# One Trainium2 core, gated cross-attention and two experts: one-row shifts, Newton steps moved to GpSimd, the row mean taken out on ScalarE, row statistics taken in the expert stage

## The chip, the cores and the metric

The kernel runs on one core of a Trainium2 chip. The time is the device time of one execution in microseconds (us), lower is better. Every profile here is of one execution on that core, and the names of engines are PE (TensorE), DVE (VectorE), ACT (ScalarE), POOL (GpSimd) and SP (SyncE, which issues most transfers).

## The reference, cut to what matters

```python
# x (16, 112, 512), ctx (16, 375, 256): the last 16 context rows are the "dca" rows
def _layernorm(x):                       # eps 1e-5, before the attention and before the experts
    return (x - mean(x)) / sqrt(var(x) + eps)
def _ln(t, w, b):                        # eps 1e-6, over the 32 values of each of the 16 heads
    return (t - mean(t)) * rsqrt(var(t) + EPS) * w + b

q = _ln(heads(_layernorm(x) @ Wq + bq), qn_w, qn_b)
k = _ln(heads(y_main @ Wk + bk), kn_w, kn_b);  v = heads(y_main @ Wv + bv)
k_dca = _ln(...); v_dca = ...            # the same of the 16 dca rows, with weights of their own
ctx = softmax(q k^T * SCALE) v  +  softmax(q k_dca^T * SCALE) v_dca     # two softmaxes, 359 and 16 keys
x1 = x + tanh(g_xattn) * (ctx @ Wo + bo)

n = _layernorm(x1)
first = argmax(n @ Wg.T) == 0            # one of two experts for each row
out = x1 + tanh(g_ffn) * (gelu(n @ W0a.T + b0a) @ W0b.T + b0b   if first else
                          relu(n @ W1a.T + b1a) @ W1b.T + b1b)
```

## The kernel before, in words

The program has three blocks, one after the other, with a meeting of all engines between them.

**prepare** (L191) splits each weight matrix into a high and a low fp32r part, so that a product takes three matmuls, subtracts the mean of each head from `wk`, `wq` and their bias rows (so that the projections come out centred), and computes the keys and values of all dca rows.

**attend** (L492) works on one batch of 112 rows after the other in a software pipeline. Its order is written out by hand, the same on all five engines: a step `b` handles the attention of batch `b` (part c), the keys and values of `b+1` (part a), the output projection of `b-1` (part d) and the row norm, Q and the first key tiles of `b+2` (part e). `run_steps` (L93) unrolls the first three and the last four steps and runs twelve in a hardware loop, two a turn. Each engine executes its list in order and waits on semaphores. The PE works through three shared PSUM banks (`work`), which a table (L45) deals out; a use of a bank waits until the one before it was read.

Five things in it are touched:

- **The row norm of x.** DVE: `row_stats` (L638) takes mean and variance of the 112 rows; ACT: `row_guess` (L837) makes `exp(-0.5*ln(v))`; DVE: `row_norm` (L646) refines it with a Newton step of three operations (`rstd`, L571) and writes the normalised rows `xn`, which PE transposes (L1055), ACT and DVE split (`x_hi`, `x_lo`) and PE multiplies with Wq.
- **The head norms.** For each of four tiles a batch (K0, Q, K1, K2) DVE adds the bias (`add_bias`, L653), ACT squares, DVE sums to a variance (`head_var`, L661), ACT guesses the reciprocal root (`guess`, L822), DVE refines it in three operations (`head_norm`, L670), and POOL scales by it, by the weight row and adds the bias row (`affine`, L968); ACT and POOL then write the high and low fp16 halves into a stack that PE transposes.
- **The shifts.** Heads go in groups of four. PE first makes a group's scores in the orientation rows x keys into the `top` banks, DVE takes the negative maximum over the 359 and over the 16 keys (`maxima`, L676) and writes them as two fp16 numbers each, high and low (`shifts`, L687). PE transposes them (L1088), ACT copies them into spare rows of `qT` (L855), and the second score matmul (L1097) subtracts the maximum by itself, since the key stack holds the number 64 in the matching rows.
- **The output rows.** DVE adds the projection to `xb` (L754), takes mean and variance of the new rows `x1` (L761 to L764), computes the router's score with the mean subtracted (L766), ACT makes the guess (L842) and DVE the Newton step (L778). Mean and reciprocal deviation are stored with the row, 514 numbers, in HBM (`x1_dram`).
- **experts** (L1211) sorts the rows by expert with index tables and works on 15 tiles of 128 rows.

For a tile t the expert stage runs so. POOL fetches the rows with an indirect transfer into one of three buffers (`fetch`, L1327), DVE normalises (`norm`, L1358) and adds the down bias (`base`), PE transposes (`turned_x`, L1571), multiplies up (24 matmuls into `hidden`), DVE adds the bias row (`bias`), ACT applies gelu, DVE picks gelu or relu (`choose`), PE transposes the hidden values and multiplies down (24 matmuls into `result`), DVE adds the result to the rows (`finish`, L1410) and POOL scatters them. PE's order is up(t), transposes of tile t+1, down(t-1), transposes of hidden t. A buffer is free for a fetch only after the finish of the tile three before it, and both indirect transfers are issued from POOL's one queue:

```python
for t in range(TILES):                       # POOL, L1339
    pool.wait_ge(s["final"], t + 1)
    ng.indirect_dma_start(...)               # scatter of tile t
    if t + 3 < TILES:
        fetch(t + 3)
```

## Time and profile before

| | before |
|---|---|
| median of 3 runs | 1009.49 us (1008.01 to 1010.84) |
| the profiled execution | 1012.87 us, span 1011.1 us |
| PE busy | 859.2 us, 85% of the span |
| DVE busy | 682.7 us, 68% |
| ACT busy | 518.6 us, 51% |
| POOL busy | 417.7 us, 41% |
| granted PE clock, mean | 0.899 of 2.4 GHz |

The span divides into 56 us of preparation, some 717 us of attention (a batch takes 41 to 42 us in the loop) and 238 us of experts, of which the last 183 are the regular tiles. A busy share is an average over these stages. The granted clock has two levels, 1.0 (2.4 GHz) and 0.5 (1.2 GHz), and a number between is a mean over a stretch with both.

### The profile page before, as it was taken

Reading aid. Unit: us, or ns where it says so; the run is one execution under the profiler, and the core shown is the slowest. Engines: PE = TensorE matmul, PEld = TensorE weight load, DVE = VectorE, ACT = ScalarE, POOL = GpSimd, SP = SyncE. Lnnn points to the kernel's source line nnn. Section 1 sums busy time; section 2 is a strip of 40 time slices with the busy share of each in tenths; the row PEclk is TensorE's granted clock in tenths of the full one; section 3 lists DMA queues with packets and bytes.
Section 4 is the critical chain, followed back from the end, with each engine's and each line's share of the span. In section 5 each row is a group of like instructions: output and inputs, shape, how many; then the busy total and the mean of one; then the engine's idle time right before and its main releaser. Section 6 shows DMA issues by size and latency. Waiting matters only on the chain. (4 is left out here: it accounts for less than half of the span.)

```text
span 1011.1 us, 18865 instructions
## 1 busy us (share of the span) xinstructions
PE 859.2 (85%) x5960; PEld 687.5 (68%) x5960; DVE 682.7 (68%) x1813; ACT 518.6 (51%) x979; POOL 417.7 (41%) x366
## 2 busy tenths in 40 slices
PE   3347889999999899999998899999986489999997
PEld 2135577777777777777777677777775367777775
DVE  6844768777887887787868788687444755555442
ACT  4225667666666676676657767666323322222221
POOL 2345655655545565555455554555000101111111
PEclk9677799998999999999989999889566789999999
DMA  7110002100100101001000010000003501000110
GB/s 233 71 55 0 25 26 68 35 11 29 36 9 28 34 3 37 9 27 37 9 27 9 28 36 9 28 10 4 10 10 114 198 21 37 32 31 29 43 43 31
DMA packets 24915, 38.77 MB, mean 38 GB/s; under 512 B 8750, under 2 KB 12846, under 8 KB 24848
## 3 DMA queue, kind: packets, MB, share of 16 engines
q1 hardware_dynamic: 22448, 30.66, 9.7%
q0 software_dynamic: 2400, 7.36, 2.1%
q8 instruction: 25, 0.41, 0.2%
q14 instruction: 42, 0.34, 0.1%
HBM read 29.83 MB, written 8.70 MB: 38 GB/s over the span
## 5 line engine op out<-in xcount | busy, mean ns | idle before, releaser
L683 DVE TENSOR_REDUCE nmax<-top 112x1 f32<-112x359 f32 x256 | 133.8, 524 | 61.3 <-PE top L1080 60.4
L864 ACT ACTIVATE p<-score 128x448 f32<-128x448 f32 (+1 forms) x192 | 97.5, 542 | 85.1 <-PE score L1097 82.1
L974 POOL TENSOR_TENSOR t_ka<-t_kb,t_r 128x512 f32<-128x512 f32 x64 | 67.1, 1049 | 125.0 <-DVE t_r L575 125.0
L989 POOL TENSOR_TENSOR stack_k<-t_ka,stack_k 128x512 f16<-128x512 f32 (+1 forms) x48 | 56.2, 1171 | 138.6 <-ACT stack_k L833 138.6
L1111 PE MATMUL pv_acc<-v_last,p 119*112 119x66 f32 x512 | 105.9, 290 | 4.6 <-DVE ctx_parts L702 3.9
L878 ACT ACTIVATE kT<-work 128x1024 f16<-128x1024 f16 (+1 forms) x96 | 88.6, 964 | 28.8 <-PE work L1072 28.6
L1111 PE MATMUL pv_acc<-v_mid,p 128*112 128x33 f32 x512 | 98.1, 275 | 0.0
L1341 POOL DMA_INDIRECT out<-x_tile,index x15 | 15.2, 1016 | 185.8 <-DVE x_tile L1410 185.8
L1111 PE MATMUL pv_acc<-v_first,p 128*112 128x33 f32 x512 | 89.9, 259 | 0.0
L1080 PE MATMUL top<-kT,qT 128*112 128x375 f16 x256 | 78.0, 372 | 10.1 <-DVE nmax L684 7.4
L1546 PE MATMUL hidden<-up_split,xt_hi 128*128 (+1 forms) x240 | 79.1, 411 | 5.9 <-DVE down_split L1356 4.3
L1111 PEld LDWEIGHTS pv_acc<-v_last,p 119*112 119x112 f32 x512 | 75.2, 188 | 11.4 <-issue 6.3
L1502 ACT ACTIVATE up_and_gelu<-up_and_gelu,keep 128x512 f32<-128x512 f32 x30 | 21.7, 724 | 114.0 <-DVE up_and_gelu L1388 114.0
L1097 PE MATMUL score<-qT,kT 128*128 128x112 f16 (+1 forms) x768 | 71.4, 238 | 7.0 <-ACT qT L855 2.9
L1562 PE MATMUL result<-down_split,h_hi 128*128 (+1 forms) x240 | 76.4, 399 | 1.1 <-DVE h_lo L1401 1.1
L1097 PEld LDWEIGHTS score<-qT,kT 128*128 128x128 f16 (+1 forms) x768 | 61.1, 128 | 23.6 <-ACT p L864 15.3
L1111 PEld LDWEIGHTS pv_acc<-v_mid,p 128*112 128x112 f32 x512 | 76.7, 192 | 0.0
L1111 PEld LDWEIGHTS pv_acc<-v_first,p 128*112 128x112 f32 x512 | 76.3, 190 | 0.0
L980 POOL TENSOR_TENSOR t_ka<-t_ka,row_kn_b 128x512 f32<-128x512 f32 (+1 forms) x48 | 65.2, 1359 | 3.8
L1072 PE MATMUL work<-identh,stack_k 128*128 128x128 f16 (+1 forms) x768 | 52.7, 221 | 15.6 <-DVE x L754 12.8
L978 POOL TENSOR_TENSOR t_ka<-t_ka,row_kn_w 128x512 f32<-128x512 f32 (+1 forms) x48 | 61.2, 1274 | 3.8
L1072 PEld LDWEIGHTS work<-identh,stack_k 128*128 128x128 f16 (+1 forms) x768 | 43.7, 100 | 27.7 <-issue 20.2
(246 smaller groups left out, 2186.3 us busy)
## 6 DMA issues: line engine op xcount, KB each, us to landing
y_raw<-in_ctxT SPq DMA_DIRECT2D x16, 375.0 KB, 3.6
x_scratch<-x SPq DMA_DIRECT2D x16, 224.9 KB, 2.6
x_raw<-in_x SPq DMA_DIRECT2D x16, 224.0 KB, 2.7
w_raw<-in_W0aT SPq DMA_DIRECT2D x3, 512.0 KB, 4.9
w_more<-in_W0bT SPq DMA_DIRECT2D x3, 512.0 KB, 5.7
vd_scratch<-vd SPq DMA_DIRECT2D x1, 1056.0 KB, 5.7
v_last<-vd_scratch SPq DMA_DIRECT2D x16, 66.0 KB, 2.0
raw_wo<-in_Wo SPq DMA_DIRECT2D x1, 1024.0 KB, 8.7
```

What stands on the lines that cost most here:

```text
L683: nv.tensor_reduce(nmax[:, h, 0:1], top[h % 2][0:T, 0:M], AX.X, ALU.max, negate=True)
L864: ns.activation(p[g % 2][k][0:KEYS[k], :], score[(3 * g + k) % 2][0:KEYS[k], 0:G * T], ACT.Exp, scale=SCALE).then_inc(s["exp_ready"], 1)
L878: ns.activation(kT[1 - st.parity][:, 8 * j:8 * j + 8, k * P:k * P + ROWS[k]], halves(tile, st, ROWS[k]), ACT.Copy).then_inc(w_free[st.bank ...
L974: ng.tensor_tensor(heads(ka[0:m, :]), heads(kbs[k][0:m, :]), rs[k][0:m, :].unsqueeze(2).to_broadcast([m, H, HD]), ALU.mult)\
L978: link(ng.tensor_tensor(heads(ka[0:m, :]), heads(ka[0:m, :]), norms[kind + "_w"][0:m, :].unsqueeze(1).to_broadcast([m, H, HD]), ALU.mult))
L980: ng.tensor_tensor(heads(ka[0:m, :]), heads(ka[0:m, :]), norms[kind + "_b"][0:m, :].unsqueeze(1).to_broadcast([m, H, HD]), ALU.add)\
L1072: last = nt.transpose(dst[:, h, :], stacks[tile][0:m, 8 * j + h, :], identh[0:m, 0:m])
L1080: nt.matmul(top[h % 2][0:T, 0:S], qT[par][:, G * g + h, :], kT[par][:, G * g + h, 0:S], start=True, stop=True).then_inc(s["top_ready"], 1)
L1097: last = nt.matmul(score[(3 * g + k) % 2][0:KEYS[k], h * T:(h + 1) * T], kT[st.parity][:, G * g + h, k * P:k * P + KEYS[k]], qT[st.parity] ...
L1111: last = nt.matmul(pv[0:T, h * VW:h * VW + width], p[g % 2][k][0:KEYS[k], cols], v[st.parity][0:KEYS[k], G * g + h, :], start=k == 2, stop ...
L1546: last = nt.matmul(hidden[j][:, :], (x_hi, x_lo)[x][:, k, :], pick(ups, e, y, k * F + j * HALF, HALF), start=m == 0, stop=m == len(parts) - 1)
L1562: last = nt.matmul(result[:, :], (h_hi, h_lo)[x][:, f, :], pick(downs, e, y, f * C, C), start=m == 0, stop=m == len(parts) - 1)
```

## The change

- The low fp16 half of the shifts is dropped: one operation for a group instead of two, and one row of 64 in the key stack.
- The Newton step of the head norms goes from three DVE operations to four POOL operations at the head of `affine`, in another algebraic form (ve is kept as -0.5 v, and a row of 1.5 is added). `ve`, `y` have two buffers.
- x is only centred, on ACT (`row_center`, between values V2 and the split of the context), and the projection Q is made of centred rows; its reciprocal deviation multiplies it in the bias add on DVE (`add_bias`), after a Newton step `row_rstd` of three operations that stands just ahead of it. DVE also writes the negative mean.
- The mean and variance of x1, ACT's guess for them and their Newton step leave the attention; x1 is stored as 512 numbers. In exchange the router weights are centred once, in prepare.
- In the expert stage DVE takes the statistics of a tile after its fetch (`stats`), POOL computes the reciprocal root with a power operation and a Newton step (`deviation`), and DVE's `norm` waits for it. `norm` and `base` of tile t+1 stand after the first bias of tile t.

The diff, cut to its core (constants, declarations, changed slices and the copies of one edit left out):

```diff
@@ attend, vector @@
+                    nv.tensor_scalar(x_neg[:, :], mv[:, 0:1], -1.0, None, ALU.mult).then_inc(s["x_mean"], 1)
                     nv.tensor_scalar(xve[:, :], mv[:, 1:2], EPS_ROW, None, ALU.add).then_inc(s["x_var"], 1)
...
-                def row_norm(n, par):
+                def row_rstd(n):
                     dve.wait_ge(s["x_rsqrt"], n + 1)
-                    link(rstd(nv, link, xr[:, :], xve[:, :], xy[:, :]))
-                    nv.tensor_scalar(xn[:, :], x_raw[par][:, :], mv[:, 0:1], xr[:, :], ALU.subtract, ALU.mult)\
-                        .then_inc(s["x_normed"], 1)
+                    link(nv.tensor_scalar(xr[:, :], xy[:, :], xy[:, :], xve[:, :], ALU.mult, ALU.mult))
+                    link(nv.tensor_scalar(xr[:, :], xr[:, :], -0.5, 1.5, ALU.mult, ALU.add))
+                    link(nv.tensor_scalar(xr[:, :], xr[:, :], xy[:, :], None, ALU.mult))
...
+                    if tile == "Q":
+                        nv.scalar_tensor_tensor(out=kb[0:m, :], in0=work[st.bank(tile)][0:m, :], scalar=xr[:, :],
+                                                in1=rows["bq"][0:m, :], op0=ALU.mult, op1=ALU.add)\
...
-                def head_norm(batch, tile):
...
-                    link(nv.tensor_scalar(hs[:, :, 0:2], nmax[:, :, :], 1.0 / UNIT, None, ALU.mult))
-                    nv.scalar_tensor_tensor(out=hs[:, :, 2:4], in0=nmax[:, :, :], scalar=1.0 / UNIT,
-                                            in1=hs[:, :, 0:2], op0=ALU.mult, op1=ALU.subtract)\
+                    nv.tensor_scalar(hs[:, :, 0:2], nmax[:, :, :], 1.0 / UNIT, None, ALU.mult)\
                         .then_inc(s["shift_ready"], 1)
...
-                        link(nv.bn_stats(bn[:, :], x1[npar][:, 0:C]))
-                        nv.memset(xve[:, :], 0.0)
-                        link(nv.bn_aggr(x1[npar][:, C:C + 2], bn[:, :]))
-                        nv.tensor_scalar(xve1[:, :], x1[npar][:, C + 1:C + 2], EPS_ROW, None, ALU.add)\
-                            .then_inc(s["x1_var"], 1)
...
@@ attend, scalar @@
+                def row_center(n, par):
+                    act.wait_ge(s["x_mean"], n + 1)
+                    ns.activation(xn[:, :], x_raw[par][:, :], ACT.Identity, bias=x_neg[:, :]).then_inc(s["x_normed"], 1)
...
                     if st.e:
+                        row_center(m, st.parity)
                         context_high(m, st.parity)
                         row_guess(m)
@@ attend, gpsimd @@
-                    pool.wait_ge(s["deviated"], n + 1)
+                    pool.wait_ge(s["rsqrt_ready"], n + 1)
+                    link(ng.tensor_tensor(newton[0:m, :], y, y, ALU.mult))
+                    link(ng.tensor_tensor(newton[0:m, :], newton[0:m, :], v, ALU.mult))
+                    link(ng.tensor_tensor(newton[0:m, :], newton[0:m, :], offset[0:m, :], ALU.add))
+                    link(ng.tensor_tensor(r, newton[0:m, :], y, ALU.mult))
@@ experts, gpsimd @@
+                def deviation(t):
+                    pool.wait_ge(s["tile_var"], t + 1)
+                    link(ng.tensor_tensor(guess[:, :], ve[:, :], power[:, :], ALU.pow))
+                    link(ng.tensor_tensor(newton[:, :], guess[:, :], guess[:, :], ALU.mult))
+                    link(ng.tensor_tensor(newton[:, :], newton[:, :], ve[:, :], ALU.mult))
+                    link(ng.tensor_scalar(newton[:, :], newton[:, :], -0.5, 1.5, ALU.mult, ALU.add))
+                    ng.tensor_tensor(rstd[:, :], newton[:, :], guess[:, :], ALU.mult).then_inc(s["tile_rstd"], 1)
...
+                deviation(0)
+                for t in range(TILES):
+                    if t + 1 < TILES:
+                        deviation(t + 1)
+                    if t:
+                        scatter(t - 1)
+                    if t and t + 2 < TILES:
+                        fetch(t + 2)
+                scatter(TILES - 1)
@@ experts, vector @@
+                def stats(t):
+                    dve.wait_ge(x1_in[t % 3], 16 * (t // 3 + 1))
+                    link(nv.bn_stats(bn[:, :], x1[t % 3][:, :]))
+                    link(nv.bn_aggr(mv[:, :], bn[:, :]))
+                    nv.tensor_scalar(ve[:, :], mv[:, 1:2], EPS_ROW, None, ALU.add).then_inc(s["tile_var"], 1)
+
                 def norm(t):
-                    dve.wait_ge(x1_in[t % 3], 16 * (t // 3 + 1))
+                    dve.wait_ge(s["tile_rstd"], t + 1)
```

The order of the instructions moves at three places that the prediction speaks of. On DVE in attend, at the opening of a step's row statistics (parts e, d and a), there stands before (`xve`, `xr`: variance and reciprocal deviation of the x rows, `t_r`: that of a key tile, `nmax`: the maxima of the next group):

```order
L643 BN_AGGR mv<-bn 112x2
L644 TENSOR_SCALAR xve<-mv 112x1
L712 TENSOR_TENSOR c_lo<-work,c_hi 128x448
L657 TENSOR_TENSOR t_kb<-work,row_bk 103x512
L573 SCALAR_TENSOR_TENSOR t_r<-t_ve,t_y 128x16
L574 TENSOR_TENSOR t_r<-t_r,t_y 128x16
L575 SCALAR_TENSOR_TENSOR t_r<-t_r,t_y 128x16
L573 SCALAR_TENSOR_TENSOR xr<-xve,xy 112x1
L574 TENSOR_TENSOR xr<-xr,xy 112x1
L575 SCALAR_TENSOR_TENSOR xr<-xr,xy 112x1
L650 TENSOR_SCALAR xn<-x_raw,mv,xr 112x512
L683 TENSOR_REDUCE nmax<-top 112x1
```

and now:

```order
L642 BN_AGGR mv<-bn 112x2
L643 TENSOR_SCALAR x_neg<-mv 112x1
L644 TENSOR_SCALAR xve<-mv 112x1
L709 TENSOR_TENSOR c_lo<-work,c_hi 128x448
L662 TENSOR_TENSOR t_kb<-work,row_bk 103x512
L682 TENSOR_REDUCE nmax<-top 112x1
```

Seven operations between the bias add of K2 and the first maximum of the group are gone, one small one is added.

On DVE in experts, from the finish of a tile to the next tile's first choice, before (`ISA` is a register instruction for the expert's address):

```order
L1410 SCALAR_TENSOR_TENSOR x_tile<-result,gates,x_tile 128x512
L1401 TENSOR_TENSOR h_lo<-turned_h,h_hi 128x512 x2
L1364 TENSOR_SCALAR xn_tile<-x_tile 128x512
L1372 ISA
L1372 TENSOR_TENSOR x_tile<-x_tile,down_b 128x512
L1388 ISA
L1388 TENSOR_TENSOR up_and_gelu<-hidden,up_rows 128x512
L1395 SCALAR_TENSOR_TENSOR up_and_gelu<-up_and_gelu,cap 128x512
```

and now:

```order
L1428 SCALAR_TENSOR_TENSOR x_tile<-result,gates,x_tile 128x512
L1419 TENSOR_TENSOR h_lo<-turned_h,h_hi 128x512 x2
L1373 BN_STATS tile_bn<-x_tile 128x6
L1374 BN_AGGR tile_mv<-tile_bn 128x2
L1375 TENSOR_SCALAR tile_ve<-tile_mv 128x1
L1406 ISA
L1406 TENSOR_TENSOR up_and_gelu<-hidden,up_rows 128x512
L1382 TENSOR_SCALAR xn_tile<-x_tile,tile_mv,tile_rstd 128x512
L1390 ISA
L1390 TENSOR_TENSOR x_tile<-x_tile,down_b 128x512
L1413 SCALAR_TENSOR_TENSOR up_and_gelu<-up_and_gelu,cap 128x512
```

Three operations, a bias add and a wait for POOL now stand between the landing of a tile and its `xn_tile`.

On POOL in experts a tile had two instructions, the scatter and a fetch. Now it has seven:

```order
L1337 TENSOR_TENSOR tile_guess<-tile_ve,power 128x1
L1338 TENSOR_TENSOR tile_newton<-tile_guess 128x1
L1339 TENSOR_TENSOR tile_newton<-tile_newton,tile_ve 128x1
L1340 TENSOR_SCALAR tile_newton<-tile_newton 128x1
L1341 TENSOR_TENSOR tile_rstd<-tile_newton,tile_guess 128x1
L1345 DMA out<-x_tile,index 1792x512
L1326 DMA x_tile<-x_scratch,index 128x512
```

The five operations of the next tile stand ahead of the scatter of the tile before, which is the order in which their inputs come. The order of PE is unchanged everywhere.

## Rows read from the trace of the kernel before

**Rows 1.** Windows by stage: length; busy PE, PEld, DVE, ACT, POOL; clock; DMA share, GB/s

```profile
184.00:688.00 504.00, 465.82 (x3769) 374.97 (x3768) 398.10 (x1206) 333.48 (x662) 281.56 (x235) 0.95 0.07 23
...
828.00:1011.00 183.00, 171.53 (x808) 136.67 (x806) 86.66 (x131) 39.86 (x66) 27.54 (x27) 0.99 0.11 37
```

**Rows 2.** PE's waits in the attention loop, 184 to 688 us: total, times, longest

```profile
PE work L1072 <- DVE x L754: 10.6, 11, 1.3
PE work L1088 <- DVE shift L692: 5.9, 10, 0.6
PE top L1080 <- DVE nmax L684: 5.8, 26, 0.6
PE work L1088 <- DVE t_kb L657: 4.7, 12, 0.5
PE pv_acc L1111 <- DVE ctx_parts L702: 3.6, 12, 0.3
PE score L1097 <- ACT qT L855: 2.1, 11, 0.2
```

**Rows 3.** Groups of DVE instructions by line, whole span

```profile
L692 DVE SCALAR_TENSOR_TENSOR shift<-nmax,shift 112x8 f16<-112x8 f32 x64 | 38.6, 604 | 2.2
...
L573 DVE SCALAR_TENSOR_TENSOR t_r<-t_ve,t_y 128x16 f32<-128x16 f32 x64 | 18.2, 284 | 18.2 <-ACT t_y L826 18.2
...
L575 DVE SCALAR_TENSOR_TENSOR xr<-xr,xy 112x1 f32<-112x1 f32 x16 | 12.2, 761 | 0.6
```

**Rows 4.** Timeline of ACT in one step of the loop

```profile
402.80 0.60 ACT L871 ACTIVATE v_last<-work 103x512 f32<-103x512 f32 x1 [1.30 <-PE work L1047]
...
406.29 0.54 ACT L855 ACTIVATE qT<-work 32x448 f16<-32x448 f16 x1
```

**Rows 5.** Timeline of DVE at the first row statistics of attend

```profile
55.41 0.69 DVE L641 BATCH_NORM_STATS2 bn<-x_raw 112x6 f32<-112x512 f32 x1 [1.65 <-DMA x_raw<-in_x]
...
56.36 0.15 DVE L644 TENSOR_SCALAR xve<-mv 112x1 f32<-112x1 f32 x1
...
59.55 0.55 DVE L650 TENSOR_SCALAR xn<-x_raw,mv,xr 112x512 f32<-112x512 f32 x1
```

**Rows 6.** Chain that ended last, in experts: start, length, what

```profile
827.98 0.76 DVE x_tile L1410
...
883.08 3.28 DMA x_tile<-x_scratch,index
886.38 0.56 DVE xn_tile L1364
...
887.64 5.61 PE result L1562 x24
...
985.44 0.87 PE turned_h L1581 x8
```

**Rows 7.** PE's wait for `xn_tile`, 688 to 1011 us: total, times, longest

```profile
PE turned_x L1571 <- DVE xn_tile L1364: 13.8, 12, 9.2
```

**Rows 8.** POOL's tensor operations by shape, in prepare

```profile
L292 POOL TENSOR_TENSOR wo_lo<-raw_wo,wo_hi 128x2048 fp32r<-128x2048 f32 x1 | 4.5, 4498 | 0.0
L292 POOL TENSOR_TENSOR wk_lo<-raw_wk,wk_hi 128x1024 fp32r<-128x1024 f32 x1 | 2.4, 2390 | 17.1 <-ACT wk_hi L400 17.1
...
L295 POOL TENSOR_TENSOR bv_cols<-bv_cols,bvd_cols 128x4 f32<-128x4 f32 x1 | 2.3, 2252 | 0.0
```

**Rows 9.** Windows of PE: length; busy; clock; DMA share, GB/s

```profile
804.00:808.00 4.00, 1.49 (x10) 0.93 0.15 57
408.00:410.00 2.00, 2.00 (x14) 0.51 0.00 0
410.00:412.00 2.00, 2.00 (x15) 0.64 0.00 0
```

**Rows 10.** Timeline of DVE at the end of attend

```profile
767.75 0.70 DVE L761 BATCH_NORM_STATS2 bn<-x 112x6 f32<-112x512 f32 x1
...
770.33 0.16 DVE L575 SCALAR_TENSOR_TENSOR x<-x,x_y 112x1 f32<-112x1 f32 x1
```

More of the change, by code:

```diff
@@ L388, in _ @@
                 low("wq")
+                dve.wait_ge(pooled, 4)
+                m = mean[0:T, 0:1]
+                link(nc.vector.tensor_reduce(m, late["wg"][:, :], AX.X, ALU.add))
+                link(nc.vector.tensor_scalar(m, m, -1.0 / C, None, ALU.mult))
+                link(nc.vector.tensor_scalar(late["wg"][:, :], late["wg"][:, :], m, None, ALU.add))
                 dve.wait_ge(value_row, 1)
@@ L569, in halves @@
             return work[st.bank(use)][:, :].bitcast(F16).rearrange("p (h k) -> p h k", h=8)[:, :, 0:n]
-        def rstd(nv, link, out_, v, guess):
-            link(nv.scalar_tensor_tensor(out=out_, in0=v, scalar=-0.5, in1=guess, op0=ALU.mult, op1=ALU.mult))
-            link(nv.tensor_tensor(out_, out_, guess, ALU.mult))
-            return nv.scalar_tensor_tensor(out=out_, in0=out_, scalar=1.5, in1=guess, op0=ALU.add, op1=ALU.mult)
         with nc.Block() as block:
@@ L1228, in experts @@
         up_b, up_rows = sb("up_b", [P, 2, KF]), sb("up_rows", [P, 2, F])
-        x1 = [sb(f"x1_tile{i}", [P, C + 2]) for i in range(3)]
+        x1 = [sb(f"x1_tile{i}", [P, C]) for i in range(3)]
+        bn, mv = sb("tile_bn", [P, 6]), sb("tile_mv", [P, 2])
+        ve, guess, newton, rstd = (sb(f"tile_{n}", [P, 1]) for n in ("ve", "guess", "newton", "rstd"))
+        power = sb("power", [P, 1])
         x3 = [sb(f"x3_tile{i}", [P, C]) for i in range(2)]
@@ L1325, in _ @@
                     ng.memset(x1[i][:, :], 0.0).then_inc(s["blank"], 1)
+                link(ng.memset(power[:, :], -0.5))
                 def fetch(t):
@@ L1338, in _, with scatter @@
                     fetch(t)
-                for t in range(TILES):
+                def deviation(t):
[5 more added lines that the diff above has]
+                    ng.tensor_tensor(rstd[:, :], newton[:, :], guess[:, :], ALU.mult).then_inc(s["tile_rstd"], 1)
+                def scatter(t):
                     pool.wait_ge(s["final"], t + 1)
@@ L1459, in _ @@
                     if t + 1 < TILES:
-                        norm(t + 1)
-                        base(t + 1)
+                        stats(t + 1)
                     if t == 0:
@@ L1465, in _ @@
                     bias(t, 0)
+                    if t + 1 < TILES:
+                        norm(t + 1)
+                        base(t + 1)
                     choose(t, 0)
```

89 lines of the change are left out of this document (39 added, 50 removed).

## The prediction

> **What bounds the kernel now.** I read the windows by stage first. In the attention loop PE is busy 465.8 of 504 us at a mean clock of 0.95, DVE 398.1, POOL 281.6; in the regular tiles of the expert stage PE is busy 171.5 of 183 at 0.99, while DVE has 86.7 and POOL 27.5 [rows 1]. So PE is the bound of both, but a different thing feeds it in each, and the change takes work off one path and puts it on the other.
>
> In the attention loop I read PE's waits. They are many and short: the reader is to see that the releasers are DVE operations (x L754, shift L692, nmax L684, ctx_parts L702, t_kb L657), 30.6 us of the 32.7 listed, each wait at most 1.3 us [rows 2]. DVE is thus late by little, often, and not the bound by its load.
>
> In the expert stage the chain that ended last is the view. It repeats one tile: POOL scatters a tile and issues the next fetch, the fetch lands 3.3 us after its issue, `xn_tile` starts the moment it has landed, PE turns it and then runs the down product, 5.61 us, whose finish frees the buffer for the next fetch [rows 6]. From the first finish (827.98) to the end of the twelfth down product after it (985.44) are 12 such tiles, 157.46 us or 13.1 each. The up product of the tile runs beside scatter and fetch and is over before `xn_tile` is there: PE waits for it, 13.8 us in 12 times with one of 9.2, so 0.4 us in a regular tile [rows 7]. **Whatever is put between the landing and `xn_tile` is therefore paid in full, twelve times.**
>
> **The expert stage, part by part.** Between landing and norm the change puts three DVE operations and five of POOL.
>
> - The DVE three stand in the attention already: from the start of bn_stats (55.41) to the end of the variance (56.36 + 0.15) they take 1.10 us [rows 5].
> - POOL's five have one element a partition. The trace shows no such operation free of company, so I go by shape: 2048 elements take 4.50 us, 1024 take 2.39, that is 2.06 ns an element and 0.28 us left for none [rows 8]. Lower bound 0.2 each, upper the four-element row of 2.25 us, which lay beside a large DVE operation. I take 0.24, and 0.07 for each of the four own waits: 5 x 0.24 + 4 x 0.07 = 1.48. The power operation is in no row; between 0.24 (like a product) and 2.25 I take 0.5, near the small end since it handles one element, so the five come to 1.74.
> - Two handovers, DVE to POOL and back, some 0.1 us together. The moved bias add (0.7 us) runs on DVE while POOL computes, and costs nothing; if POOL were done in less it would cost the difference. What is behind the wait on DVE, base, choose and the second bias, has the 5.6 us of the down product as cover.
>
> Sum 1.10 + 1.74 + 0.1 = 2.94 a tile, 12 x 2.94 = **+35.3 us**. Tile 0 pays it once more, since DVE stood idle for its fetch: +2.9; the statistics of tile 1 follow in the same DVE run: +1.1.
>
> **The clock.** PE's pause ahead of the turn grows from 0.4 to 3.3 us in each tile. What the clock does after such a pause I take from the one place with dense products on both sides: in 804 to 808 PE was busy 1.49 of 4 us and the clock fell to 0.5 at its end (mean 0.93) [rows 9]. A cold stretch costs what its windows lack: in the loop (1 - 0.51) x 2 + (1 - 0.64) x 2 = 1.7 us [rows 9]. Behind the pause stand turn and down product, all on the path. I take it in 8 of 10 tiles: 12 x 0.8 x 1.7 = **+16.3**; bounds 0 and 20.4. The Trainium skill, TensorE: Matmul & The Clock Gate, section HAM oscillation, describes just such a loop, in which the wait of every tile lets the clock fall and every tile starts cold; by that rule it would be all twelve, 4 us more and 1037 in all. The trace agrees as to the fall (0.93, then 0.5), and has no loop to show the rest.
>
> **The end of attention.** After the last projection DVE did statistics (from 767.75), router and Newton step until 770.49 before the rows were stored [rows 10]; now the store waits for the router product alone, some 0.85 us after 767.7. **-1.9**. The centring of the router row in prepare (some 1.3 us more on DVE) displaces a product of POOL of the same length behind it: 0.
>
> **The attention, part by part.** DVE loses per batch: four second shift operations (0.604 mean), four head Newton steps (0.284 for the first operation of each and about 0.2 for the other two), the x rows' Newton step with its last operation at 0.761, xn (0.55 or more, [rows 5]), and the statistics of x1 (0.7 and small ones); it gains four small ones. That is some 9 us of 33 (398.1 in some 12 batches), but only what PE waits for counts [rows 3]. Going through the waits of the loop [rows 2]:
>
> - x L754 (10.6): it stood behind the head norm of K2, which waited for ACT. Gone but for 1: -9.6.
> - shift L692 (5.9): the operation is dropped: -5.9.
> - ctx_parts L702 (3.6) stands behind the shifts: -3.2. nmax (5.8) stood behind xn once a batch and is otherwise PE's own pace: -2.9.
> - t_kb L657 (4.7): it loses the shift ahead of it and gets the three operations of `row_rstd`: 0.
> - score L1097 behind ACT's qT (2.1): ACT runs without a gap from V2 (402.80) to the shift rows (ending 406.83) [rows 4], and the centring, 0.6 us, is put into this very run. PE waits 0.5 more a batch, 12 batches: +6.
>
> Together -15.6 in 504 us; in the ramps before and after I take a third of the rate for as many batches again, -3.3. In the first batch xn ended at 60.10; now it can be there 0.8 us after 56.5: -2.8 [rows 5]. The loop's clock of 0.95 is worth 504 x 0.05 = 25 us [rows 1]; fewer pauses should return a third: -8, bounds 0 and -25. The Newton steps on POOL are four operations of about 0.25 us a tile, 16 a batch, some 4.5 us with waits on an engine that idles 44% of the loop; they start when ACT's guess is there and not when DVE comes to them, so the chain to the stack is no later: 0. Sum **-29.7**.
>
> The Trainium skill speaks against this move: SBUF — State Buffer, section Who interferes with whom, says that a DVE instruction with two SBUF inputs and a GpSimd instruction that reads SBUF shut each other out. The stretched rows agree (0.761 for one element a row, 0.604 for eight) [rows 3]. More small POOL operations would mean more such meetings, and if each of the 16 a batch held DVE up by its 0.25 us ahead of a maximum, the loop would lose up to 4 us a batch and gain nothing (rival 4); I do not take it, since the change also takes DVE's small two-input operations away.
>
> **Sum.** 35.3 + 2.9 + 1.1 + 16.3 - 1.9 - 29.7 = +24. The profiled execution took 1012.87 us, 3.4 over the median of the runs; I put the difference on the median, 1009.49: **1033 us**.
>
> **Rivals.**
>
> 1. *The clock stays up in the expert stage* (a pause of 3 us is not enough). For it: pauses of 0.4 us a tile leave it at 0.99 [rows 1, 7]. Then +24 - 16.3 = +8, 1017 us. Chance 0.17.
> 2. *Attention was held by DVE's order alone.* The other side: all waits behind DVE go (30.6), ACT's run is hidden after all (no +6), the clock of the loop comes back (25) and the ramps follow (6): -62; with the expert stage at +39.4 - 1.9 and half of its cold stretches, +8, that is -16, 993 us. It decides once the loop gives more than 54 us. For it: every named releaser but one is DVE. Against: it needs nearly every wait to end and every cold stretch to go, while PE was busy through the whole of 408 to 412 at a clock near 0.5 [rows 9], so that not every cold stretch has a wait inside. Chance 0.16.
> 3. *The power operation is dear*, 2.25 us or more: 13 x 1.75 = +23 more, 1056 us. Chance 0.10.
> 4. *Attention gains nothing*: the centring holds the scores up and POOL's small operations are shut out by DVE. +24 + 30 = +54, 1063 us. Chance 0.07.
>
> **How the numbers follow.** My own case has 0.50, with a range of 1018 to 1050 from the bounds of the clock and of POOL's operations. The range for all cases: 1000 to 1060; it leaves out the far half of rival 2 and most of rival 4. A measurement here can tell 0.3%, 3 us, from no change. Faster: rival 2 and a little of rival 1, 0.17. Same: the low edge of rival 1, 0.05. Slower: 0.78.
>
> **What would show it.** In the profile after: the time from one tile's finish to the next grows from 13.1 to 17 to 18 us; `xn_tile` waits for `tile_rstd` of POOL, some 3 us behind the landing; PE's wait for `xn_tile` is over 3 us a tile, and the clock of the tiles is 0.85 to 0.9. In the attention loop the waits behind L754 and the shifts are gone, the wait of the scores for qT has grown to over 6 us, and a batch takes 39 to 40 us for 41.3. It is wrong if the tiles take under 15.5 us, if a batch takes under 38, or if POOL's power operation is above 1 us.

## The result, and the profile after

The changed kernel takes **1053.24 us** (median of 4 runs, 1051.15 to 1061.63) where the kernel before, run beside it, takes 1008.75 us: ratio 1.048, 95% interval 1.043 to 1.052. It is 45 us slower; 1033 was forecast, with a range of 1018 to 1050 for the case that I held likeliest and of 1000 to 1060 over all cases. The profiled execution took 1053.87 us (span 1052.1), 41.0 more than that of before, which with 1012.87 lay 4 us over the median of its runs.

The windows by stage of the changed kernel, with the columns of [rows 1]: the attention loop, and the twelve tiles from the first finish on.

```profile
812.50:1026.48 213.98, 172.52 (x722) 137.51 (x721) 90.99 (x156) 37.53 (x60) 41.61 (x84) 0.89 0.08 28
180.00:670.00 490.00, 460.87 (x3759) 371.67 (x3757) 301.55 (x911) 332.20 (x644) 321.30 (x429) 0.95 0.07 23
```

In the tiles PE is now busy 172.5 of 214.0 us at a clock of 0.89, where it was busy 171.5 of 183 at 0.99 [rows 1]. The attention loop (second line) looks almost as before. The chain that ended last shows what a tile has become (start, length, what):

```profile
868.35 3.33 DMA x_tile<-x_scratch,index
...
871.71 0.70 DVE tile_bn L1373
...
872.89 0.58 POOL tile_guess L1337
...
874.59 0.56 DVE xn_tile L1382
...
875.19 1.04 PE turned_x L1592 x4
876.23 6.80 PE result L1583 x24
```

The fetch lands 3.3 us after its issue as before, but then come the statistics on DVE and the root on POOL before the norm, and turn and down product run partly cold: 1.04 and 6.80 us, while a warm down product takes 5.61 [rows 6]. The timelines of the two engines in one tile give the new piece in full. First DVE (start, length, engine, line, operation; in brackets the idle time before and who ended it):

```profile
818.99 0.69 DVE L1373 BATCH_NORM_STATS2 tile_bn<-x_tile 128x6 f32<-128x512 f32 x1 [4.14 <-DMA x_tile<-x_scratch,index]
819.72 0.18 DVE L1374 BATCH_NORM_AGGREGATE tile_mv<-tile_bn 128x2 f32<-128x6 f32 x1
819.93 0.15 DVE L1375 TENSOR_SCALAR tile_ve<-tile_mv 128x1 f32<-128x1 f32 x1
820.05 0.69 DVE L1406 TENSOR_TENSOR up_and_gelu<-hidden,up_rows 128x512 f32<-128x512 f32 x1
821.86 0.55 DVE L1382 TENSOR_SCALAR xn_tile<-x_tile,tile_mv,tile_rstd 128x512 f32<-128x512 f32 x1 [1.12 <-POOL tile_rstd L1341]
```

POOL in the same tile:

```profile
820.17 0.56 POOL L1337 TENSOR_TENSOR tile_guess<-tile_ve,power 128x1 f32<-128x1 f32 x1 [3.60 <-DVE tile_ve L1375]
820.82 0.19 POOL L1338 TENSOR_TENSOR tile_newton<-tile_guess 128x1 f32<-128x1 f32 x1
821.09 0.19 POOL L1339 TENSOR_TENSOR tile_newton<-tile_newton,tile_ve 128x1 f32<-128x1 f32 x1
821.36 0.19 POOL L1340 TENSOR_SCALAR tile_newton<-tile_newton 128x1 f32<-128x1 f32 x1
821.64 0.19 POOL L1341 TENSOR_TENSOR tile_rstd<-tile_newton,tile_guess 128x1 f32<-128x1 f32 x1
```

From the landing (818.99) to the norm (821.86) are 2.87 us. The moved bias add (820.05) lies beside POOL's work and costs nothing. What it does to PE stands in the waits of the twelve tiles (total, times, longest), where [rows 7] had 13.8 with one of 9.2:

```profile
PE turned_x L1592 <- DVE xn_tile L1382: 41.5, 12, 3.7
```

That is 3.5 us in each tile. In the attention loop, PE's waits of the same stretch as [rows 2], 184 to 688 us:

```profile
PE score L1087 <- ACT qT L839: 9.5, 12, 0.8
PE work L1078 <- DVE t_kb L658: 5.7, 12, 0.5
PE work L1037 <- ACT kT L862: 3.5, 12, 0.5
PE work L1062 <- DVE x L746: 2.5, 11, 0.3
PE score L1087 <- ACT p L848: 2.2, 9, 0.3
PE top L1070 <- DVE nmax L683: 1.9, 12, 0.2
```

The long wait for the output rows (10.6) is down to 2.5, those for the shifts and ctx_parts are gone; in their place the scores wait 9.5 for qT, and the turn of the shift rows 5.7 for the bias add of Q (L658), which has `row_rstd` ahead of it.

**Where the 41 us are.** From the first finish (812.50) to the start of the turn that follows the twelfth down product (1026.48) are 213.98 us, 17.83 a tile for 13.12: +56.5. The experts begin 19.2 us earlier (754.09 for 773.33), and from there to the first finish it takes 58.4 for 54.7: +3.8. The sum is 41.1. Of the 19.2, the loop gives only 6.4: from the third to the sixteenth `bn_stats` of the x rows are 13 batches of 40.58 us (112.82 to 640.36), 41.07 before (112.47 to 646.40). The drain of the last batches, from there to the first POOL instruction of experts, gives 13.2 (113.7 for 126.9). Its windows, before and then changed:

```profile
646.40:773.33 126.93, 108.92 (x767) 89.88 (x766) 71.42 (x231) 56.54 (x111) 34.15 (x30) 0.76 0.03 9
640.36:754.09 113.73, 96.73 (x763) 78.81 (x761) 56.50 (x176) 55.91 (x106) 40.76 (x54) 0.86 0.03 10
```

PE idles 18.0 and 17.0 us in them; nearly all of the 13.2 is PE's own work, at a clock of 0.76 and of 0.86. And it is a number of this execution: four of the kernels below have the attention of before unchanged, and their drain takes 120.3 (before_four), 120.5 (delay2), 124.5 (delay4) and 124.6 us (delay1). Against those the change gives 7 to 11.

### The profile page after: what moved, and what is told of

Its sections match the earlier page's. It is cut to its first block and busy times, and to the rows that moved or that the text cites. A ratio compares the mean times of both kernels' runs of the same rounds, so it can differ in the third digit from the quotient of the medians.

```text
span 1052.1 us, 18849 instructions
## 1 busy us (share of the span) xinstructions
PE 867.3 (82%) x5960; PEld 693.1 (66%) x5960; DVE 582.5 (55%) x1493; ACT 521.9 (50%) x963; POOL 495.1 (47%) x699
## 5 line engine op out<-in xcount | busy, mean ns | idle before, releaser
L1101 PE MATMUL pv_acc<-v_last,p 119*112 119x66 f32 x512 | 102.9, 284 | 1.1 <-ACT p L848 0.6
L1583 PE MATMUL result<-down_split,h_hi 128*128 (+1 forms) x240 | 89.8, 460 | 1.1 <-DVE h_lo L1419 1.1
L1345 POOL DMA_INDIRECT out<-x_tile,index x15 | 16.1, 1071 | 152.4 <-DVE x_tile L1428 152.4
L1070 PE MATMUL top<-kT,qT 128*112 128x375 f16 x256 | 74.5, 369 | 4.4 <-DVE nmax L683 3.0
L1101 PEld LDWEIGHTS pv_acc<-v_last,p 119*112 119x112 f32 x512 | 72.3, 181 | 7.2 <-issue 0.9
L1523 ACT ACTIVATE up_and_gelu<-up_and_gelu,keep 128x512 f32<-128x512 f32 x30 | 21.6, 721 | 109.0 <-DVE up_and_gelu L1406 109.0
L1101 PEld LDWEIGHTS pv_acc<-v_mid,p 128*112 128x112 f32 x512 | 74.2, 186 | 0.0
L1101 PEld LDWEIGHTS pv_acc<-v_first,p 128*112 128x112 f32 x512 | 73.7, 184 | 0.0
L966 POOL TENSOR_TENSOR t_ka<-t_ka,row_kn_w 128x512 f32<-128x512 f32 (+1 forms) x48 | 63.9, 1330 | 3.8
L968 POOL TENSOR_TENSOR t_ka<-t_ka,row_kn_b 128x512 f32<-128x512 f32 (+1 forms) x48 | 60.9, 1269 | 3.8
L1583 PEld LDWEIGHTS result<-down_split,h_hi 128*128 128x128 f32 x240 | 52.9, 227 | 13.6 <-issue 1.3
L1037 PE MATMUL work<-wk_hi,y_hi 128*128 128x512 f32 (+1 forms) x96 | 45.7, 477 | 16.7 <-ACT v_first L855 9.3
```

The lines of the kernel that those rows point to most:

```text
L966: link(ng.tensor_tensor(heads(ka[0:m, :]), heads(ka[0:m, :]), norms[kind + "_w"][0:m, :].unsqueeze(1).to_broadcast([m, H, HD]), ALU.mult))
L968: ng.tensor_tensor(heads(ka[0:m, :]), heads(ka[0:m, :]), norms[kind + "_b"][0:m, :].unsqueeze(1).to_broadcast([m, H, HD]), ALU.add)\
L1070: nt.matmul(top[h % 2][0:T, 0:S], qT[par][:, G * g + h, :], kT[par][:, G * g + h, 0:S], start=True, stop=True).then_inc(s["top_ready"], 1)
L1101: last = nt.matmul(pv[0:T, h * VW:h * VW + width], p[g % 2][k][0:KEYS[k], cols], v[st.parity][0:KEYS[k], G * g + h, :], start=k == 2, stop ...
L1583: last = nt.matmul(result[:, :], (h_hi, h_lo)[x][:, f, :], pick(downs, e, y, f * C, C), start=m == 0, stop=m == len(parts) - 1)
```

## The experiments

Twelve kernels were run, in three groups, each beside runs of the kernel before on the same chip; those gave 1008.29, 1005.87 and 1008.65 us, so results are compared by ratio. A tile is the mean of the twelve from the first finish on, a batch the mean of 13 from the third `bn_stats` of the x rows on, both in the one profiled execution of each kernel. Those of nocenter_four (959.57 us) and shifts_only (975.76) were the fastest of their kernels, 8 and 4 us under the median, so their loops are shown somewhat too good.

| kernel | median us | ratio (95%) | batch | tile |
|---|---|---|---|---|
| before | 1008.75 | 1 | 41.07 | 13.12 |
| changed | 1053.24 | 1.048 (1.043 to 1.052) | 40.58 | 17.83 |
| attn_only | 1006.27 | 1.000 (0.996 to 1.004) | 40.77 | 13.21 |
| stats_only | 1066.22 | 1.053 (1.048 to 1.058) | 41.04 | 18.02 |
| delay4 | 1068.38 | 1.057 (1.055 to 1.060) | 40.88 | 17.91 |
| delay2 | 1035.17 | 1.032 (1.028 to 1.036) | 40.93 | 15.43 |
| delay1 | 1017.06 | 1.013 (1.010 to 1.015) | 40.94 | 13.83 |
| four_buffers | 996.95 | 0.988 (0.984 to 0.992) | 40.68 | 12.67 |
| before_four | 999.33 | 0.995 (0.992 to 0.997) | 41.05 | 12.51 |
| late_four | 983.97 | 0.978 (0.974 to 0.982) | 39.71 | 12.66 |
| shifts_only | 980.20 | 0.973 (0.965 to 0.981) | 38.87 | 13.17 |
| newton_only | 994.28 | 0.986 (0.979 to 0.993) | 39.72 | 13.18 |
| nocenter_four | 967.71 | 0.959 (0.952 to 0.965) | 38.26 | 12.66 |
| attn_late_four | 978.29 | 0.969 (0.962 to 0.975) | 39.36 | 12.51 |

### The change in two halves: attn_only, stats_only

`attn_only` takes the three edits of the attention and leaves the statistics of x1 in it, with the expert stage as before; `stats_only` takes the other half. Their diffs are the two halves of the diff above. In `attn_only` a filler operation of the x1 statistics,

```diff
                         link(nv.bn_stats(bn[:, :], x1[npar][:, 0:C]))
                         nv.memset(xve[:, :], 0.0)
```

now stands between the variance of x and its Newton step, which therefore yields 1.5 times the guess, so Q is off by a factor ahead of its head norm; number and shape of the instructions are those of the edit.

attn_only:

> The three edits of the attention (one-row shifts, head Newton steps on GpSimd, centring on ScalarE) with the row statistics of x1 and the expert stage as before. My theory: these edits are worth little, since a batch of the changed kernel takes 40.6 us for 41.1 and the last batches drain some 11 us faster; so 990 to 1003 us, ratio 0.982 to 0.995, tiles at 13.1 us. Rival, the forecast's own term: the attention gives 30 us, 979 us. Rival: the gain seen in the attention came from taking the x1 statistics out of it (six DVE operations a batch), and the three edits alone give nothing: 1006 to 1012 us.

stats_only:

> Only the row statistics of x1 move from the attention to the expert stage; shifts, Newton steps and centring as before. My theory: 12 tiles at 17.8 us for 13.1 (+56), about 4 more at the first tiles, 2 less at the end of the attention: 1063 to 1068 us, or up to 6 us less if the statistics were what held the attention's drain. Rival (the latency alone counts, and the cold clock of the changed kernel's tiles comes from elsewhere): tiles at 16.1 us, 1045 us or less.

`attn_only` gave nothing (1.000 within 0.4%), neither my 990 to 1003 nor the 30 us of the forecast. The number is that of the third theory; the later runs show another reason for it. `stats_only` alone costs 54 us by its ratio (58 by the medians), as its expectation had it: the expert stage does all of the harm, 18.02 us a tile with none of the other edits.

### Is it the latency alone? delay4, delay2, delay1

```diff
                     dve.wait_ge(x1_in[t % 3], 16 * (t // 3 + 1))
...
+                    for i in range(4):
+                        link(nv.bn_stats(idle[i][:, :], x[:, 0:C]))
                     nv.tensor_scalar(xn[:, :], x[:, 0:C], x[:, C:C + 1], x[:, C + 1:C + 2], ALU.subtract, ALU.mult)\
```

This is the kernel before with 4, 2 or 1 idle operations between landing and norm. Nothing moves to POOL and no list is reordered.

> The kernel before, with four more DVE bn_stats operations on the landed tile, results unused, just ahead of its norm (0.71 us each, 2.9 to 3.1 us together). It adds nothing but latency at that place. My theory: this is all that the moved statistics do, so tiles take 13.1 + 3.0 + a cold stretch of 1.7 to 1.8 us = 17.8 us, PE's clock in the tiles falls to 0.90, and the kernel takes 1062 to 1070 us. Rival (the clock falls for another reason, such as what POOL does in the tile): tiles at 16.1 us, clock 0.97 or more, 1045 us.

> The same with two, 1.5 us together. Theory A with the step above 1.9 us of pause: tiles at 14.6 us, clock 0.97 or more, 1027 us. Theory A with the step below it, or theory B: tiles at 16.2 us, clock about 0.90, 1048 us.

> The kernel before with one extra bn_stats (0.71 us and a wait of its own, 0.75 together) between the landing of a tile and its norm, result unused. With four of them the tile went from 13.1 to 17.9 us, of which 3.0 are the operations and 1.8 are cold stretches. Theory A (the clock falls by a threshold in the pause, and a pause of some 1.2 us is below it): tiles at 13.9 us, clock 0.98 or more, 1018 us. Theory B (any pause longer than before brings a cold stretch): tiles at 15 us or more, 1033 us.

Four of them, 3.0 us, give tiles of 17.91 us and 1068.38 us, as much as stats_only, and as expected. So latency at this one place, with what it does to the clock, is enough. The weaker doses show that the clock's part comes in steps. PE's wait for `xn_tile` in the twelve tiles, first in delay1:

```profile
PE turned_x L1574 <- DVE xn_tile L1367: 15.4, 12, 1.5
```

In delay2:

```profile
PE turned_x L1574 <- DVE xn_tile L1367: 23.3, 12, 2.1
```

In delay4:

```profile
PE turned_x L1574 <- DVE xn_tile L1367: 40.6, 12, 3.5
```

At 1.3 us of pause a tile takes 13.83, that is 0.71 more, the operation and nothing else. At 1.9 it takes 15.43, 2.3 more for 1.5 of operations: six of the twelve tiles last 14.6 to 14.8 and six 16.1 to 16.3. At 3.4 every tile has its cold stretch: 4.8 more for 3.0. The stretches themselves come in two sizes: nine of the twelve tiles last 17.4 to 17.7 us and three 18.7 to 18.9, that is 1.3 to 1.6 and 2.6 to 2.7 over the 16.1 that 13.12 and 3.0 make. The chain of delay2 shows a cold tile and a warm one next to each other:

```profile
843.92 0.56 DVE xn_tile L1367
...
844.52 0.65 PE turned_x L1574 x4
845.18 7.14 PE result L1565 x24
...
852.34 0.76 DVE x_tile L1413
...
860.75 0.66 PE turned_x L1574 x4
861.40 5.60 PE result L1565 x24
```

7.14 and 5.60 us for the same 24 matmuls. The expectation for delay1 by theory A (13.9, 1018 us) held; of delay2 neither did for the kernel, since the step isn't sharp: the 14.6 and 16.2 us of its two theories are the two kinds of tile, and the kernel fell between.

### Taking the latency off the path: four_buffers, before_four

```diff
+        x1 = x1 + [ring[RING - 1][:, 0:C]]
...
-                    if t >= 3:
-                        pool.wait_ge(s["final"], t - 2)
+                    if t == 3:
+                        pool.wait_ge(s["w_lo"], len(CHUNKS))
+                    if t >= 4:
+                        pool.wait_ge(s["final"], t - 3)
...
-                    if t and t + 2 < TILES:
-                        fetch(t + 2)
+                    if t + 3 < TILES:
+                        fetch(t + 3)
```

The fourth tile buffer lies in a weight staging buffer that is read for the last time in tile 0; all indices modulo 3 become modulo 4. `before_four` is the same edit of the kernel before.

> The changed kernel with a fourth buffer for the tiles of rows (in a weight buffer that is free by then), so that a tile is fetched one tile earlier and its statistics and their Newton step lie beside the up product. My theory (the loss is latency between landing and norm, with the clock fall that it brings): the wait of PE for xn_tile goes to nothing, tiles take 12.5 to 13.2 us, the clock of the tiles is back at 0.97 to 1.0, and the kernel takes 985 to 1002 us, faster than both. Rival (DVE's longer list or POOL's small operations beside the fetches slow the tile by themselves): tiles at 14.5 us or more, 1015 us or more.

> The kernel before with a fourth tile buffer. If PE's own pace in the changed kernel with four buffers (12.66 us a tile) is that of the tile's work alone, it is reached here too: tiles at 12.7, 5 us less in all, 1003 us. Rival (the statistics in the expert stage are then no cost at all, and leaving them there is the whole gain of the changed kernel): the same 1003 us, so that the 997 of the changed kernel with four buffers is due to the attention part; should this kernel take 998 us or less, the change gives nothing even with the buffer.

The window of the twelve tiles in four_buffers:

```profile
815.65:967.80 152.15, 152.15 (x724) 122.10 (x723) 90.38 (x157) 37.63 (x60) 40.88 (x83) 1.00 0.11 37
```

PE is busy in all of the window, at a clock of 1.00; a tile takes 12.67 us, and no wait for the norm is left. The kernel is 1.2% faster than before, as expected. POOL's five operations and DVE's longer list are all still there and cost 0.16 us a tile (12.67 for the 12.51 of before_four). The same buffer gives the kernel before 0.5% (999.33 beside 1005.87 in their group, 6.5 us), about the 12 x 0.61 = 7.3 that its tiles lose in the profiles; its expectation was 1003. So of the 1.2% nearly half is the buffer's own, and beside before_four the change gains some 0.7%, with intervals that meet at 0.992. The loss of the change is thus not the work that it adds but a fetch that is issued one tile too late to hide it.

### What holds the attention back: late_four, nocenter_four, shifts_only, newton_only, attn_late_four

`late_four` is four_buffers with one call moved on ACT:

```diff
                     if st.e:
-                        row_center(m, st.parity)
                         context_high(m, st.parity)
...
                         shift_rows(st, "mt1", 1)
+                    if st.e:
+                        row_center(m, st.parity)
```

`nocenter_four` is four_buffers without the centring edit (x is normalised on DVE and Q has a plain bias add, as before). `shifts_only` and `newton_only` are the kernel before with that one edit; `attn_late_four` has the three edits of the attention with the centring moved, the x1 statistics in the attention (their filler sent elsewhere) and four buffers.

> The changed kernel with four tile buffers (996.95 us) and the centring of x on ScalarE moved behind the copy of the shift rows mt1. My theory (the centring stands in ScalarE's run ahead of the shift rows, which is why the scores wait 9.5 us for qT in the loop): that wait goes back to about 2 us and a batch from 40.6 to 40.1, 989 to 993 us. Rival (PE's next transposes of x then wait for the centred rows, or the scores' wait comes from elsewhere in ScalarE's run): 995 to 1003 us, the wait for qT stays over 6 us or x waits for xn instead.

> The changed kernel with four tile buffers, but x is normalised on DVE as before (no centring on ScalarE, no scaling in the bias add of Q). My theory (the centring stands ahead of the copy of the shift rows on ScalarE, and the scores' wait of 0.8 us a batch for qT costs with its cold stretches what the centring saves): the wait for qT is 2 us, the loop's clock 0.97 or more, and the kernel takes 983 to 990 us, as fast as the one with the centring moved back (984). Rival (the centring earns its place once it is moved): 990 to 998 us.

> Only the one-row shifts, all else as before. In the loop of before, PE waits 5.9 us for the shifts and 3.6 us for ctx_parts, which stands behind them. If waits are what counts, 9 us less: 998 us or less. If the gain of a wait is given back in cold stretches or as a wait for the next thing: 1003 to 1008 us.

> Only the Newton steps of the head norms on GpSimd (four operations a tile), all else as before. In the loop of before PE waits 10.6 us for the output rows x, which stand behind a head norm that waits for ScalarE. My theory: those 10 us go, 997 to 1002 us, and the drain of the last batches is some us shorter. Rival (the rule on the shared port of DVE and GpSimd, or a longer chain to the stack): no gain or a loss, 1006 us or more.

> The three edits of the attention with the centring moved back, the statistics of x1 in the attention as before, and four tile buffers. It differs from the fastest so far (984 us) only in where the statistics of x1 stand. My theory (with four buffers they are hidden in the expert stage, while in the attention they stand in the drain of the last batches, where they cost 2 to 8 us): 986 to 992 us, tiles at 12.5 us for 12.66. Rival (they are hidden in both places): 981 to 985 us.

The shifts alone bring 2.7% (20 to 35 us), the Newton steps alone 1.4%; "998 us or less" was right, and so was my case for the Newton steps, at 994 a little better than its range. The shifts give nearly three times the 9.5 us of waits that stood behind them. From the windows of 112 to 640 us (PE busy 484.5 of 528 before, 498.1 in shifts_only), PE idles 3.39 us a batch before and 2.20 then, and is busy 37.7 and 36.7: of the 2.2 us a batch, 1.2 are waits and 1.0 is the clock (0.96 and 0.98). Neither has the loss that the rivals named: POOL's busy time in 112 to 640 us goes from 294.5 to 350.7 in newton_only and the batch falls by 1.35 us.

What the dropped shift operation had cost DVE stands in the timeline of before, with POOL beside it:

```profile
187.23 0.17 DVE L691 TENSOR_SCALAR shift<-nmax 112x8 f16<-112x8 f32 x1
187.32 1.16 POOL L989 TENSOR_TENSOR stack_k<-t_ka,stack_k 128x512 f16<-128x512 f32 x1 [1.41 <-ACT stack_k L833]
187.43 1.08 DVE L692 SCALAR_TENSOR_TENSOR shift<-nmax,shift 112x8 f16<-112x8 f32 x1
```

L692 reads two tensors, takes 0.17 us where it is alone, and here ends with POOL's operation. Of its 64 executions 35 take over 0.3 us: in each a POOL operation had begun before it, and it ended within 0.03 us of that one. None of the other 29 had one. The last Newton operation of the x rows (L575 on `xr`) does the same, 0.16 us in 6 of 16 and 1.12 in 10. So DVE and POOL do shut each other out in the kernel before, and the change removes such operations from DVE: its `row_rstd`, written with `tensor_scalar`, takes 0.26, 0.15 and 0.21 us in all 16 batches, in 14 of them with a POOL operation under way before the last.

The centring takes back what they bring: with it 0.988, without it 0.959, some 29 us (996.95 and 967.71 by the medians; before_four has 0.995). The window from 112 to 640 us, some 13 batches, shows how. nocenter_four:

```profile
112.00:640.00 528.00, 502.88 (x4241) 402.31 (x4240) 348.54 (x1023) 369.36 (x717) 364.00 (x484) 0.99 0.08 26
```

late_four:

```profile
112.00:640.00 528.00, 492.52 (x4083) 394.43 (x4082) 328.25 (x989) 364.65 (x708) 349.57 (x466) 0.97 0.08 25
```

four_buffers:

```profile
112.00:640.00 528.00, 496.48 (x3979) 399.69 (x3978) 320.67 (x966) 354.51 (x687) 341.82 (x456) 0.93 0.08 25
```

PE's waits in that window in nocenter_four:

```profile
PE work L1033 <- ACT kT L859: 4.0, 14, 0.5
...
PE score L1083 <- ACT qT L836: 2.2, 12, 0.2
...
PE work L1074 <- DVE t_kb L661: 0.4, 2, 0.2
```

In four_buffers:

```profile
PE score L1087 <- ACT qT L839: 10.3, 13, 0.8
PE work L1078 <- DVE t_kb L658: 6.4, 13, 0.7
```

The two waits that the centring brings are 8 us for qT (10.3 for 2.2) and 6 for the bias add of Q (6.4 for 0.4). PE idles 31.5 of 528 us in four_buffers and 25.1 in nocenter_four, 2.43 and 1.82 us a batch; so all waits together are worth 0.6 us of the 2.4 that separate the batches (40.68 and 38.26), 8 us in 13. The other 1.8 us, 23 in 13 batches, are PE's own work running slower: the clock is 0.93 and 0.99. That is 31 us for the profiled pair, of which the execution of nocenter_four was a fast one. Windows of PE around one wait of four_buffers (length; busy; clock; DMA):

```profile
568.00:570.00 2.00, 2.00 (x22) 1.00 0.00 0
570.00:572.00 2.00, 1.20 (x15) 0.89 0.00 0
572.00:574.00 2.00, 2.00 (x20) 0.50 0.00 0
574.00:576.00 2.00, 2.00 (x13) 0.75 0.00 0
```

And the wait itself in the timeline:

```profile
571.35 0.76 PE L1087 MATMUL score<-qT,kT 128*128 128x112 f16 x8 [0.80 <-ACT qT L839]
```

PE idles 0.80 us for qT, and from there the clock is at 0.50, and the next two microseconds are half warm again (0.75). In this batch and the one before it there are two such stretches each, one within 0.4 us of the wait for qT and one some 2.4 us behind that for the bias add (0.46 to 0.48 us). ACT's timeline there shows how the centring (L824) stands in its run from V2 to the shift rows:

```profile
566.59 0.60 ACT L855 ACTIVATE v_last<-work 103x512 f32<-103x512 f32 x1 [1.85 <-PE work L1037]
567.08 0.71 ACT L824 ACTIVATE xn<-x_raw,x_neg 112x512 f32<-112x512 f32 x1
567.69 0.82 ACT L833 ACTIVATE y_hi<-y_raw 128x750 fp32r<-128x750 f32 x1
568.41 0.19 ACT L828 ACTIVATE xln<-xve 112x1 f32<-112x1 f32 x1
568.63 0.20 ACT L829 ACTIVATE xy<-xln 112x1 f32<-112x1 f32 x1
568.74 1.92 ACT L862 ACTIVATE kT<-work 128x1024 f16<-128x1024 f16 x2
570.68 0.54 ACT L839 ACTIVATE qT<-work 32x448 f16<-32x448 f16 x1
```

The run has no gap, as it had none before [rows 4], and qT comes 0.6 us later. In late_four the centring follows the shift rows; the wait for qT is back at 2.2, but the scores now wait 12.7 us for `p`, the exponentials (1.1 in four_buffers), up to 0.9 us at a time; that for the bias add stays (6.4). The sum of waits is no smaller than in four_buffers (PE idles 35.5 us of the 528), yet the clock is 0.97 and the batch 39.71. My expectation had the wait right, but 984 us lies under its 989 to 993, since it had no clock in it. By place alone the centring thus costs 10 us (0.988 and 0.978); the other 19 to nocenter_four go with its work on ACT and with `row_rstd` on DVE, which these runs don't separate.

Of the twelve, nocenter_four is the fastest, 967.71 us, 4.1% below the kernel before (0.959) and 8% below the change. My expectation for it was 983 to 990, too high again by a term of the clock: in its window one cold stretch is left, at 128 us, in the first batches. In attn_late_four the x1 statistics are back in the attention; at 978 us it fell below both expectations (986 to 992 and 981 to 985), 0.9% under late_four with intervals that overlap. With four buffers the place of the statistics is worth little either way.

## Why the prediction came out as it did

**The expert stage** was right in mechanism and nearly in size. Landing to norm: 2.94 forecast, 2.87 measured, of which 1.09 are DVE's three operations (1.10) and 1.66 POOL's five with their waits (1.74): 0.56 for the power operation and 0.19 for each of the others, where I had 0.5 and 0.24. Twelve times it is 34.4 for my 35.3. Tile 0 and the statistics of tile 1: +3.8 for +4.0, though kernels with the expert stage of before scatter by more than the difference there (54.1 to 56.8 us). Rival 3, a power operation of 2.25 us, is out at 0.56.

**The cold stretches** were undersized, 22.1 us for 16.3: 56.5 less 34.4. I took 8 of 10 tiles at 1.7 us; here eleven of the twelve had one (the first tile lasts 16.27 us, all others 17.35 or more), at 2.0 each in the mean: eight of them make the tile 1.1 to 1.6 us longer than the first, the three others (18.8 to 19.0 us) 2.5 to 2.7. The single stretch that I priced from [rows 9] was of the smaller size. The Trainium skill, TensorE: Matmul & The Clock Gate, section HAM oscillation, which I weighed against my 0.8, had every tile start cold. In this kernel the trace agrees for all tiles but the first; delay1 has a pause in each tile too, of 1.3 us, and no cold stretch. Rival 1 (the clock stays up) is out; delay1 shows what it would have looked like.

**The attention** is the step that failed: -29.7 (and -1.9 for its end) forecast, -19.2 in all measured, and the loop is where it failed: -23.6 forecast (-15.6 of waits, -8 of the clock), -6.4 measured in 13 batches. The drain, at -13.2 for -3.3, made up for much of that, and by luck: the forecast has no term for the clock there. The waits themselves went as forecast. For x, shift, ctx_parts and nmax I had -21.6; they went by 8.1, 5.9, 3.6 and 3.9, that is 21.5. For qT I had +6 and it was +7.4. Missing were t_kb (+1.0 where I put 0) and two waits that I had not listed, kT (now 3.5) and `p` (now 2.2). And wrong was the term of the clock, -8: I let it come back with the pauses, in proportion. The loop's clock is 0.95 in both kernels, since the two new waits bring stretches of their own. Without them it is 0.99, as nocenter_four shows. So the centring, priced at +6, costs 29 by the medians; in the profiled pair it is 31, of which 8 are waits and 23 are clock. Rival 2 (attention gives 62) did not come, but with the centring left out and the latency hidden the kernel is 41 us below before, 36 of them over the fourth buffer alone (0.959 and 0.995). Of rival 4, the loss is refuted by newton_only: four more POOL operations a tile, 0.22 us each, and the kernel gains 1.4%. The shutting out itself is real, as L692 shows; it was a price of the kernel before, and my sum held its removal only as the waits of PE behind L692 (-5.9 and -3.2). Its other half, the centring holding the scores, fits attn_only: the three edits of the attention together gave 0, with waits of 10.3 us for qT. That it is the centring that eats the gain was shown with four buffers only.

Two small terms were off as well. For the first batch I had -2.8, but the centred rows were there 1.7 us earlier and not 2.8 (58.42 for 60.10), since the statistics of the first rows begin 1.15 us later (56.56 for 55.41). They do so in stats_only too, and not in attn_only, so it most likely goes with the centring of the router row in prepare, which I had put at 0; the third batch then starts 0.35 us later than before. And the -3.3 for the ramps doesn't follow from its own words: a third of 15.6 is 5.2.

**The drain**, -3.3 forecast for the ramps, gave 13.2. The end of attention was right: from the last projection's addition to the store of its rows are 1.51 us (749.86 to 751.37) for 3.54 (766.97 to 770.51), -2.0 for -1.9. The rest is clock, and some 2 to 7 us of it are scatter of the kernel before. What the x1 statistics have to do with it stays open: without them the stretch takes 118.1 us in stats_only, with them 118.3 in attn_only and 120.3 to 126.9 with the attention of before.

In the profiles the total is +41 for +24: 5.8 more from the cold tiles, 12.4 from the attention and its end, 1.1 less from latency and first tiles.

**What stays open.** What makes one pause in the loop bring a cold stretch and another not. Between 112 and 640 us the clock falls 20 times in four_buffers, 7 times in late_four, twice in attn_late_four and once in nocenter_four. The sum of waits doesn't decide it: late_four idles more than four_buffers with a better clock, and attn_late_four more still, 38.6 of the 528 us, at 0.99. Nor does the length: the kernel before waits up to 1.3 us for x [rows 2] at 0.95 to 0.96, shifts_only has the same wait at 0.98. A wait of 0.5 us for t_kb was followed by a stretch in those batches of four_buffers, while late_four and attn_late_four have the same wait in every batch, and between 540 and 640 us neither has a stretch. What PE did around the pause may decide it; no run here isolates that.

## What to carry to other kernels

Price a pause of PE twice, as the wait and as the matmuls behind it, which may run cold; in a loop of equal turns the second part comes in steps and can be three times the first (the centring in one pair of profiles: 8 and 23 us). Before work is moved to the consumer's side of a transfer, look at when the transfer is issued: one more buffer turned a loss of 45 us into a gain of 12, some 5 of which it gives without the move too. Look in the trace for small operations of one engine that end with a large one of another: dropping one that takes 0.17 us alone, four a batch, was worth 27 us. And split a bundle of edits: here two that are worth 27 and 14 us alone gave nothing together with a third.

## What the runs showed of the hardware

- POOL's operations on one element a partition take 0.19 us, the power operation 0.56 to 0.58, each with some 0.08 us to the next that waits for it (timeline of POOL above). The 128x16 ones of the head norms take 0.22. The small ones lie at the lower bound that I drew from [rows 8], 0.2; what made the one operation of 2.25 us so long was not tried.
- A pause of 1.3 us in every tile left the clock at 1.00, one of 1.9 us brought a cold stretch in half of the tiles, and one of 3.4 in all; each cost 1.1 to 1.6 us, or some 2.6 where the clock stayed down longer. In the attention loop of four_buffers 0.5 and 0.8 us were followed by one, and in late_four waits of 0.5 and 0.87 us mostly were not (7 stretches in 13 batches).
- Batches of two kernels with the same matmuls differ by 2.4 us of which only 0.6 is idle time of PE: its busy time is no constant of the kernel (a batch holds 38.2 us of it in four_buffers, 36.4 in nocenter_four).
- Two small DVE operations that read two SBUF tensors (L692, and L575 on `xr`) end with a POOL tensor operation that began before them: L692 took 1.08 us for 0.17 in the lines above, and over 0.3 in 35 of its 64 executions. The `tensor_scalar` ahead of it (L691) ran beside POOL at 0.16 to 0.17 us in 25 of its 64.
- Five kernels with the attention of before unchanged (before, before_four, delay1, delay2, delay4) have batches of 40.88 to 41.07 us, and differ by 6.6 us in the drain.
